# New instruction orders inside a pair of heads, and the second head's row sums spread by TensorE

## What was changed

All five order strings are replaced. In the front, the weights of head 1 are loaded at the very start, TensorE spreads their sums (`spread2`), and head 2's load, sums and transfers are issued in the front. The value block B12 gets a place of its own in `xb` (8 blocks, not 7), and two of the sums of blocks move from `qk32` into a free part of `pT`, so that some waits on T1, T3 and T4 go. The `put` and `get` steps lose a second wait each, and `squares` becomes three slices of f16. The core of the diff:

```diff
 TENSOR_ORDERS = ("""
-    pv1@-1 s3@0 v0@0 s4@0 v1@0 x1@1 s5@0 v2@0 x2@1 s6@0 v3@0 o4@-1 x3@1 s7@0 x4@1 x5@1 o5@-1 x6@1 x7@1 v4@0 o6@-1
-    v5@0 s0@1 pv0@0 s1@1 x1@2 o7@-1 s2@1 v6@0 s3@1 v7@0 o0@0 x2@2 s4@1 o1@0 s5@1 o2@0 pv1@0 s6@1 o3@0 x3@2 s7@1 o4@0
-    x4@2 o5@0 x5@2 x6@2 o6@0 x7@2 o7@0 pv0@1 o0@1 s0@2 o1@1 s1@2 o2@1 s2@2 o3@1""", """
-    y0@2 y1@2 turn4@2 turn5@2 turn6@2 turn7@2 v0@2 v1@2 v2@2 s0@2 v3@2 y2@2 s1@2 y3@2 s2@2 v4@2 s3@2 v5@2 s4@2 v6@2
-    s5@2 v7@2 x1@3 s6@2 x2@3""", "")
+    pv1@-1 s4@0 v0@0 s5@0 v1@0 x3@1 v2@0 s6@0 v3@0 x4@1 s7@0 x5@1 o4@-1 x6@1 o5@-1 x7@1 v4@0 o6@-1 x1@2 v5@0 s0@1
+    x2@2 o7@-1 s1@1 pv0@0 s2@1 v6@0 o0@0 s3@1 o1@0 v7@0 o2@0 s4@1 o3@0 s5@1 pv1@0 s6@1 x3@2 s7@1 o4@0 x4@2 o5@0 x5@2
+    x6@2 o6@0 x7@2 o7@0 pv0@1 x1@3 o0@1 s0@2 o1@1 s1@2 x2@3 o2@1 s2@2 o3@1 s3@2""", """
+    spread2@2 y0@2 y1@2 turn4@2 turn5@2 turn6@2 turn7@2 v0@2 s0@2 v1@2 s1@2 v2@2 v3@2 y2@2 s2@2 y3@2 s3@2 x1@3 v4@2
+    s4@2 x2@3 v5@2 s5@2 x3@3 v6@2 s6@2 v7@2 s7@2""", "")
 VECTOR_ORDERS (the front)
-    nlo0@2 nlo1@2 nlo2@2 nlo3@2 sc1@2 stat4@2 ... sum1@2 sc0@3 y2@2 m1@2 l1@2 sum2@2 ... m6@2 l6@2 part3@2
+    nlo0@2 nlo1@2 nlo2@2 nlo3@2 sc1@2 sc0@3 stat4@2 ... m6@2 l6@2 part3@2 a3@3 v7@2 m7@2 sc0@4 l7@2
 SYNC_ORDERS (the front)
-    lqk0@3 put0@3 get0@3 lo0@2 t0@2 t1@2 t2@2 t3@2
+    lqk0@4 lo0@2 t0@2 put0@4 get0@4 t1@2 t2@2 t3@2 t4@2
@@ the loads at the start
             load_values(sp, 0)
+            load_head(sp, 1, 1)
             for t in range(4, NT):
                 sp.dma_start(res[:, t, :], x_v[:, t, :]).then_inc(x_in[t], 16)
@@ bounds
-                if first:
-                    dve.wait_ge(spread_done, n + 1)
-                    rows = psC[:, 3, n * P:(n + 1) * P]
+                if isinstance(g, int) and (GH * g + j <= 1 or n and g + j // GH == 0):
+                    k = (0, 2)[GH * g + j] if n == 0 else 1
+                    dve.wait_ge(spread_done, k + 1)
+                    rows = psC[:, 3, k * P:(k + 1) * P]
@@ spread
+                n, at, count = ((0, 0, 1), (1, 2, 1), (0, 1, 2))[k]
+                pe.wait_ge(rows_max[n], count)
+                if k == 2:
+                    pe.wait_ge(bounded[0], 1)
+                    pe.wait_ge(bounded[1], 1)
+                nc.tensor.transpose(psC[:, 3, k * P:(k + 1) * P], wmax[:, at:at + 1].to_broadcast([P, P]),
                                     ident[:, :]).then_inc(spread_done, 1)
```

More of the change, by code:

```diff
@@ L21 @@
 HI, LO = 0, 1
-B11, B21, T3, B22, T1, T2, T4 = range(7)
+B11, B21, B12, B22, T1, T2, T3, T4 = range(8)
 A11, A12, S3, S4, S1, S2, A22 = range(7)
@@ L40 @@
 TENSOR_ORDERS = ("""
-    pv1@-1 s3@0 v0@0 s4@0 v1@0 x1@1 s5@0 v2@0 x2@1 s6@0 v3@0 o4@-1 x3@1 s7@0 x4@1 x5@1 o5@-1 x6@1 x7@1 v4@0 o6@-1
-    v5@0 s0@1 pv0@0 s1@1 x1@2 o7@-1 s2@1 v6@0 s3@1 v7@0 o0@0 x2@2 s4@1 o1@0 s5@1 o2@0 pv1@0 s6@1 o3@0 x3@2 s7@1 o4@0
-    x4@2 o5@0 x5@2 x6@2 o6@0 x7@2 o7@0 pv0@1 o0@1 s0@2 o1@1 s1@2 o2@1 s2@2 o3@1""", """
-    y0@2 y1@2 turn4@2 turn5@2 turn6@2 turn7@2 v0@2 v1@2 v2@2 s0@2 v3@2 y2@2 s1@2 y3@2 s2@2 v4@2 s3@2 v5@2 s4@2 v6@2
-    s5@2 v7@2 x1@3 s6@2 x2@3""", "")
-SCALAR_ORDERS = ("""
[L48 to L54, removed]
@@ L56 @@
-VECTOR_ORDERS = ("""
[L57 to L64, removed]
+    pv1@-1 s4@0 v0@0 s5@0 v1@0 x3@1 v2@0 s6@0 v3@0 x4@1 s7@0 x5@1 o4@-1 x6@1 o5@-1 x7@1 v4@0 o6@-1 x1@2 v5@0 s0@1
@@ new lines @@
+    x2@2 o7@-1 s1@1 pv0@0 s2@1 v6@0 o0@0 s3@1 o1@0 v7@0 o2@0 s4@1 o3@0 s5@1 pv1@0 s6@1 x3@2 s7@1 o4@0 x4@2 o5@0 x5@2
+    x6@2 o6@0 x7@2 o7@0 pv0@1 x1@3 o0@1 s0@2 o1@1 s1@2 x2@3 o2@1 s2@2 o3@1 s3@2""", """
+    spread2@2 y0@2 y1@2 turn4@2 turn5@2 turn6@2 turn7@2 v0@2 s0@2 v1@2 s1@2 v2@2 v3@2 y2@2 s2@2 y3@2 s3@2 x1@3 v4@2
+    s4@2 x2@3 v5@2 s5@2 x3@3 v6@2 s6@2 v7@2 s7@2""", "")
+SCALAR_ORDERS = ("""
+    r1@0 e6@-1 h6@-1 r0@1 e7@-1 h7@-1 qk2@0 pv0@-1 qk3@0 snap0@1 qk1@0 e0@0 h0@0 e1@0 h1@0 mx0@2 e2@0 h2@0 e3@0 h3@0
+    e4@0 v0@0 pv1@-1 h4@0 qk0@1 e5@0 v1@0 v2@0 h5@0 v3@0 e6@0 h6@0 e7@0 mx0@3 r0@2 h7@0 qk1@1 qk2@1 mx1@2 qk3@1 v4@0
+    v5@0 snap0@2 e0@1 h0@1 e1@1 h1@1 pv0@0 e2@1 v6@0 h2@1 e3@1 h3@1 v7@0 e4@1 h4@1 qk0@2 e5@1 h5@1 pv1@0""", """
+    nhi0@2 nhi1@2 mx1@2 nhi2@2 nhi3@2 mx0@3 keep0@2 keep1@2 keep2@2 keep3@2 r1@2 root1@2 r0@3 y0@2 vhi0@2 vhi1@2
+    y1@2 nhi4@2 nhi5@2 nhi6@2 nhi7@2 keep4@2 keep5@2 keep6@2 keep7@2 v0@2 e0@2 h0@2 v1@2 e1@2 h1@2 v2@2 v3@2 y2@2
+    e2@2 h2@2 y3@2 part0@2 e3@2 h3@2 mx0@4 part1@2 snap0@3 v4@2 e4@2 h4@2 v5@2 e5@2 h5@2 part2@2 v6@2 part3@2 e6@2
+    h6@2 v7@2 r0@4 e7@2 h7@2""", "")
@@ new lines @@
+VECTOR_ORDERS = ("""
+    m0@0 o0@-1 m1@0 l0@0 o1@-1 l1@0 a2@1 o2@-1 m2@0 m3@0 l2@0 l3@0 o3@-1 m4@0 m5@0 pv1@-1 l4@0 a3@1 v0@0 v1@0 v2@0
+    l5@0 m6@0 rv0@0 a4@1 v3@0 m7@0 a5@1 l6@0 sc0@2 o4@-1 a6@1 a7@1 o5@-1 l7@0 v4@0 o6@-1 v5@0 m0@1 l0@1 a2@2 m1@1
+    o7@-1 l1@1 pv0@0 m2@1 o0@0 m3@1 l2@1 o1@0 v6@0 l3@1 v7@0 m4@1 o2@0 m5@1 sc1@2 l4@1 o3@0 l5@1 pv1@0 m6@1 a3@2
+    m7@1 o4@0 sc0@3 l6@1 a4@2 o5@0 a5@2 a6@2 a7@2 o6@0 l7@1 pv0@1 o7@0""", """
+    nlo0@2 nlo1@2 nlo2@2 nlo3@2 sc1@2 sc0@3 stat4@2 stat5@2 stat6@2 stat7@2 scale1@2 apply4@2 apply5@2 apply6@2
+    apply7@2 y0@2 y1@2 nlo4@2 nlo5@2 nlo6@2 nlo7@2 v0@2 m0@2 sum0@2 l0@2 v1@2 m1@2 sum1@2 l1@2 v2@2 v3@2 y2@2 m2@2
+    l2@2 y3@2 part0@2 m3@2 l3@2 part1@2 v4@2 m4@2 l4@2 a2@3 sum2@2 v5@2 m5@2 l5@2 sum3@2 part2@2 v6@2 m6@2 l6@2
+    part3@2 a3@3 v7@2 m7@2 sc0@4 l7@2""", "")
@@ L66 @@
 SYNC_ORDERS = ("""
-    t2@-1 t3@-1 t4@-1 put0@1 t5@-1 t6@-1 lqk0@2 get0@1 t7@-1 t0@0 put0@2 t1@0 t2@0 t3@0 t4@0 lo0@0 get0@2 t5@0 lv0@2
-    t6@0 lqk0@3 t7@0 put1@2 t0@1 t1@1 lo0@1 get1@2""", """
-    lqk0@3 put0@3 get0@3 lo0@2 t0@2 t1@2 t2@2 t3@2""", "")
+    put1@0 put0@1 t0@-1 get1@0 t1@-1 get0@1 t2@-1 t3@-1 lo0@-1 t4@-1 t5@-1 t6@-1 lqk0@2 t7@-1 t0@0 put0@2 t1@0 t2@0
+    get0@2 t3@0 t4@0 lqk0@3 t5@0 lv0@2 t6@0 lo0@0 t7@0""", """
+    lqk0@4 lo0@2 t0@2 put0@4 get0@4 t1@2 t2@2 t3@2 t4@2""", "")
@@ L71 @@
 POOL_ORDERS = ("""
-    sum0@1 wv2@0 qk0@1 qk2@1 wqk0@2 qk1@1 wo0@0 qk3@1 sum0@2 qk0@2 wv0@2 wo0@1 qk2@2 qk1@2 wv1@2 qk3@2 wqk0@3""", """
+    sum0@1 qk0@1 wv2@0 wqk0@2 qk2@1 qk1@1 qk3@1 wo0@0 sum0@2 wv0@2 wv1@2 qk0@2 wqk0@3 wo0@1 qk2@2 qk1@2 qk3@2""", """
     wqk0@2 wk0@2 wv0@2 wv1@2 wqk0@3 sum0@3""", "")
@@ L78 @@
 NB = 4
-BANKS = "301201230123012012301230123012301230123012"
+BANKS = "301230123012301201230120123012301230123012"
 FFN_CHAINS = ([(0, n) for n in range(4)] + [(1, n) for n in range(4)] + [(0, n) for n in range(4, 8)]
@@ L258, in build @@
         wmax = sb("wmax", [P, 3], F32)
-        squares = sb("squares", [P, 2 * 512], F32)
+        squares = sb("squares", [P, 3, 2 * 512], F16)
         wrow = sb("wrow", [P, 3, P], F32)
@@ L265, in build @@
         w_all = sb("w_all", [P, 3, DC, D], F32R)
-        with nc.sbuf_tensor("xb", [P, 7, 2, 2, CH], F16) as xb, nc.sbuf_tensor("pT", [P, 2, BLOCKS, P], F16) as pT:
+        with nc.sbuf_tensor("xb", [P, 8, 2, 2, CH], F16) as xb, nc.sbuf_tensor("pT", [P, 2, BLOCKS, P], F16) as pT:
             pass
@@ L273, in build @@
                for t in (pT[:, 1, 32:64, :], pT[:, 1, 0:32, :])]
-        t32 = [t[:, :, :].rearrange("p (k c) s -> p k c s", c=2) for t in (xn, qk32)]
+        t32 = [xn[:, :, :].rearrange("p (k c) s -> p k c s", c=2),
+               pT[:, 1, 64:96, :].rearrange("p a s -> p (a s)").bitcast(F32).rearrange("p (k c s) -> p k c s", k=2, c=2)]
         X11, X21, X12, X22 = (x32[k // 2][:, k % 2] for k in range(4))
@@ L311, in build @@
         turn_go = sem("turn_go")
-        queue_go = sem("queue_go")
         max_go = sem("max_go")
@@ L381, in build @@
         T_SUMS = ((XT3, X12, X22), (XT2, X11, XT3), (XT1, X12, X11), (XT4, X21, XT2))
-        T_PARTS = ((T2, XT2), (T1, XT1), (T4, XT4), (T3, XT3))
+        T_PARTS = ((T2, XT2), (T3, XT3), (T1, XT1), (T4, XT4))
         T_READY = {T2: 2, T1: 3, T3: 1, T4: 4}
@@ L404, in rows_to_dram @@
             at = 2 if n else j % 2
[L405 to L412, removed]
+            (wait_pair if n else wait)(q, rows_max[n], g, 1, j, 1)
             q.dma_start(wmax_dram[at:at + 1, :].rearrange("a p -> p a"), wmax[:, at:at + 1]) \
@@ L418, in rows_from_dram @@
             at = 2 if n else j % 2
[L419 to L426, removed]
+            (wait_pair if n else wait)(q, rows_out[n], g, 16, j, 0 if n else -16)
             q.dma_start(wrow[:, at, :], wmax_dram[at, :].partition_broadcast(P)).then_inc(rows_in[n], 16)
@@ L470, in sync_steps @@
                         if isinstance(g, int) and GH * g + j == 1 and n == 0:
-                            sp.wait_ge(t32_done, 4)
+                            sp.wait_ge(t_lo, 4)
                         sp.dma_start_transpose(pT[:, j % 2, rows_of(n), :], p16[:, n % 4, 0:2 * (n + 1) * P]) \
@@ L662, in sum_hi_part @@
                 act.wait_ge(t32_done, T_READY[block])
-                if block == T3:
-                    act.wait_ge(plain_done, 4)
-                    act.wait_ge(done["v"], NT)
                 nc.scalar.activation(xb[:, block, HI, :, :], src, ACT.Copy).then_inc(t_hi, 1)
@@ L691, in row_squares @@
```

(30 more changed lines are left out.)

## The program it belongs to

```python
x = L0_attn_hidden_states                       # (1, 1024, 512)
h = layernorm(x)
q = (h @ wq).reshape(B, S, 32, 192)[..., :128]  # only 128 of 192 are used
k, v = per head from (h @ wkv)
probs = softmax(causal(q k^T * 192 ** -0.5))
x = x + (probs @ v).reshape(B, S, 4096) @ wo
x = x + ffn(layernorm(x))      # three products with +1/-1 matrices, relu between
```

## Baseline

| | |
|---|---|
| median of 3 runs | 1177.06 us (1173.53 to 1177.54) |
| the profiled execution | 1173.75 us, span 1171.9 us |
| mean granted TensorE clock | 0.987 of full speed |
| TensorE busy | 1092.5 us, 93% of the span |
| VectorE busy | 895.7 us, 76% |
| ScalarE busy | 677.0 us, 58% |
| GpSimd busy | 677.7 us, 58% |
| TensorE busy from 30 to 60 us | 19.90 of 30 us, clock 0.85 |
| TensorE busy from 60 to 90 us | 15.57 of 30 us, clock 0.78 |
| TensorE busy from 600 to 664 us | 62.35 of 64 us, clock 1.00 |

### One profiled run, no edit

One profiled execution on the slowest core, in us unless ns is written; L12 is line 12 of the kernel. 1 busy time (PEld: TensorE's weight loads), 2 busy tenths in 40 slices (PEclk: granted clock), 3 DMA queues, 4 the chain that ended last, 5 costly groups with the idle time before them and its releaser, 6 DMA issues. The chain is left out here.

```text
span 1171.9 us, 22406 instructions
## 1 busy us (share of the span) xinstructions
PE 1092.5 (93%) x6216; PEld 655.7 (56%) x6216; DVE 895.7 (76%) x1799; ACT 677.0 (58%) x1335; POOL 677.7 (58%) x694
## 2 busy tenths in 40 slices
PE   4658999999999999999999999999999999999898
PEld 3424555656556565656555565656555565655577
DVE  6556778787878787887878787887877787886873
ACT  5446565656566565656566556656566556655453
POOL 2406766656666766656666756656666756655400
PEclk9878999999999999999999999999999999999999
DMA  3126574646554474645554474545654474644601
GB/s 125 28 70 112 99 125 85 126 102 125 98 113 87 98 128 83 123 104 125 101 115 82 101 130 83 122 103 123 107 112 76 102 130 83 117 91 83 118 1 72
DMA packets 367800, 117.41 MB, mean 100 GB/s; under 512 B 313248, under 2 KB 361632, under 8 KB 367776
## 3 DMA queue, kind: packets, MB, share of 16 engines
q1 hardware_dynamic: 367776, 117.12, 50.9%
HBM read 39.45 MB, written 2.12 MB: 35 GB/s over the span
## 5 line engine op out<-in xcount | busy, mean ns | idle before, releaser
L1113 PE MATMUL psC<-xb,wqk 128*128 128x512 f16 x1350 | 323.7, 383 | 6.4 <-ACT x L671 4.1
L978 DVE CUSTOM_DVE_ANT_0 psS<-psS,mask,undo_qk 128x128 f32<-128x128 f32 (+7 forms) x256 | 210.9, 824 | 117.3 <-PE psS L1113 103.7
L549 POOL TENSOR_TENSOR qkT<-qk,qkT 128x512 f16<-128x512 f32 x124 | 143.1, 1159 | 246.5 <-ACT qkT L712 246.5
L1113 PE MATMUL psC<-wos,attn 128*128 128x512 f32 x768 | 249.7, 435 | 28.5 <-DVE attn L968 26.8
L719 ACT ACTIVATE psS<-psS,negmax 128x128 f32<-128x128 f32 (+7 forms) x256 | 182.6, 713 | 136.4 <-DVE negmax L978 134.2
L1113 PE MATMUL psS<-qkT 128*128 128x512 f16 (+3 forms) x1152 | 232.5, 330 | 24.4 <-DVE p L985 12.0
L985 DVE SCALAR_TENSOR_TENSOR p<-psS,p 128x128 f16<-128x128 f32 (+7 forms) x256 | 192.6, 753 | 42.3 <-ACT p L727 40.8
L1113 PEld LDWEIGHTS psC<-xb,wqk 128*128 128x128 f16 x1350 | 123.9, 98 | 162.2 <-issue 34.0
L1231 PE MATMUL psC<-pT,v 128*128 128x512 f16 (+3 forms) x1152 | 199.5, 328 | 0.8 <-DMA pT<-p 0.6
L1001 DVE SCALAR_TENSOR_TENSOR res<-psC,rinv,res 128x512 f32<-128x512 f32 x256 | 189.3, 744 | 6.9 <-DVE rinv L992 3.3
L1113 PE MATMUL psC<-wvs,xb 128*128 128x256 f16 x1536 | 190.5, 275 | 0.0
(11 more groups left out here) (90 smaller groups left out, 925.4 us busy)
## 6 DMA issues: line engine op xcount, KB each, us to landing
raw<-in_L_attn_wkv SPq DMA_DIRECT2D x64, 256.0 KB, 3.5
raw<-in_L_attn_wq SPq DMA_DIRECT2D x32, 256.0 KB, 3.5
raw<-in_L_attn_wo SPq DMA_DIRECT2D x32, 256.0 KB, 4.0
pT<-p SPq DMA_TRANSPOSE x256, 4.3
wrow<-wmax_rows SPq DMA_DIRECT2D x46, 64.0 KB, 3.4
res<-in_L_attn_hidden_states SPq DMA_DIRECT2D x8, 256.0 KB, 5.7
out<-res SPq DMA_DIRECT2D x8, 256.0 KB, 2.0
raw<-in_L_ffn_k SPq DMA_DIRECT2D x3, 256.0 KB, 4.5
```

The costliest lines, as they stand in the source:

```text
L549: nc.gpsimd.tensor_tensor(lo, qk32[:, AT[n], :], hi, ALU.subtract) \
L978: nc.vector.tensor_tensor_reduce(row, row, mask[:, S - width:S], undo_qk[:, j % 2:j % 2 + 1], 3e38, ALU.add, ALU.min, negmax[:, n:n + 1]). ...
L1113: last = nc.tensor.matmul(out_ap, w, x, start=k == 0, stop=k == len(terms) - 1)
```

## Timing with the edit

Change in run time: -1.1%.

The changed kernel takes 1162.49 us, the median of 4 runs (1161.33 to 1162.77), against 1175.93 us of the kernel before, measured beside it. The ratio is 0.9885, with a 95% interval of 0.9865 to 0.9906: faster by 1.15%, 13.4 us by the medians. The profiled executions, 1171.9 us before and 1160.7 us after, are 11.2 us apart, and these 11.2 us can be placed. (The kernel before scatters, from 1173.5 to 1177.5 us in its four runs, and the one profiled, 1173.75 us, is near the lower end; hence 11.2 and not 13.4 us.)

A forecast was written before the change was run, and what follows sets the result against it. The prediction took TensorE to bound the loop, and the chain of head 0's softmax and head 1's weights the front. From 1177 us it took 12 for the loop and 11 for the front: 1154 us, range 1140 to 1171.

The forecast's parts named there:

- the forecast of the loop: Loop over pairs: the new order hides up to 20 us of TensorE waiting, of which 12 us are counted as gain.
- x1 between pv0 and o0: Second head of each pair: a next-head product, some 1.47 us of matmuls, makes TensorE's 1.56 us wait for split attention nearly vanish.
- some of them should wait half a microsecond: Loop: steps the new order brings closer, such as pv0 and o0 of the first head, wait anew; 12 of 20 us remain.
- The front: Before the loop: early sums of heads 1 and 2 remove TensorE idle times of 6.88 and 11.25 us; 11 of 18.1 us counted.
- Both waits of VectorE for sums through DRAM: Front: waits of 5.57 us for head 1, which goes, and 8.06 us for head 2, which should go.
- The delay of a microsecond or two: Front: the earlier load of head 1 delays four tiles of x by a microsecond or two.
- The end: End of the kernel: its time stays within a microsecond or two.
- strongest way to a slower kernel: Loop: new bank plan and closer steps cost TensorE 2.5 us more waiting per pair, 37 us over 15 pairs, giving 1203 us.

## Afterwards

### Why the time was right and its reasons half wrong

The prediction was 1154 us with a range of 1140 to 1171 us; the measured 1162.5 us lies in it, and the direction was right. The forecast gain was 23 us, 12 from the loop and 11 from the front. The main cause of the measured gain is the front: with the new front and the old loop the kernel took 1165.5 us, 8.5 us under the 1174.0 us of the kernel before beside it, and the trace of the changed kernel is 7.3 us ahead in the first pair of heads, of 11.2 us at the end. Of the rest, 3 us come from the last pair, and under 1 us from the 14 periods between. So the time lies in the range with 23 us forecast and about half of that measured: the forecast of the loop failed, 12 us against nothing, and that of the front was too high.

**The loop: the mechanism was right, the sum was wrong.** The step said that x1 between pv0 and o0 covers a wait of 1.56 us in each pair, and that closer neighbours elsewhere would give back a part, so that 12 us remain. The first half is shown: with x1 moved out of that gap, and its copy on ScalarE with it, the wait of 1.56 us came back, the period rose from 65.76 to 67.06 us and the time to 1182.1 us. One size in it was too high: x1 was counted with the 1.47 us of its record, but the step behind it can start 1.11 us after it, so that some of the wait was left. The term that failed is "some of them should wait half a microsecond", for which 8 of the 20 us were set aside, 0.57 us a pair: four new waits of 0.17 to 0.73 us came to 1.73 us a pair. With 0.62 us left of the old wait that is 2.35 us in place of some 2.2 us before, and the period went from 65.72 to 65.76 us. The longest of them, 0.73 us, is x1 of the next pair's first head, which the new order put ahead of the moment when GpSimd has its weights split (it would have started at 607.6 us, the weights were ready at 608.3 us). With that one product put one step later the period fell to 65.13 us and the time to 1153.6 us. So the forecast of 1154 us is what the change would have given without this one wait; that the two numbers agree is chance, as other terms were off too.

The equal periods before and after looked like a limit elsewhere, another engine or a ring of waits at 65.7 us. The kernel with that one product a step later rules that out: with nothing changed but this and two banks, the period fell 0.63 us below it.

**The front: right in kind, 11 us forecast, 7.3 us measured.** Both waits of VectorE for sums through DRAM (5.57 and 8.06 us) went, as forecast. With head 1's sums sent through DRAM again, the wait was 5.42 us and the kernel 5.0 us slower than the changed one; with head 2's sums taken back into the loop, 9.0 us slower. These 5.0 and 9.0 us are not shares of the 7.3 us, as together they are more: under the new order a product x1 of head 2 stands ahead of head 1's first scores, and with late sums TensorE waited 15.31 us for the weights of that product, where it had idled 11.25 us in the kernel before. The delay of a microsecond or two that was forecast for four tiles of x did not show: VectorE started on them at 20.02 us, 19.88 us before. What the step left out is the DMA queue. Head 2's put and get, the transfers that take its sums through DRAM, now in the front, stood in the queue before the transposes of tiles 1 to 4. The put could not start before 48.26 us, the get not before 55.80 us, and ScalarE waited 2.67 us for a buffer that a transpose had to free. With two transposes moved ahead of the put and one between put and get, the kernel took 1159.7 us, 2.8 us less, and the front stood 10.7 us ahead of the kernel before: the forecast 11 us, but for the queue.

**The end: a change within a microsecond or two was forecast, 3.2 us were measured.** With the old loop and the new front, the kernel lost its 3 us only after pv0 of the second head in the fifteenth pair. In the last pair there are no products for a next pair. The step that waits for GpSimd in every other pair is then missing, while the old order's waits of 1.56 us for the split attention and of 1.59 us for a PSUM bank at o6 are gone. From pv0 of the fifteenth pair to pv0 of the last it took 60.14 us before and 56.63 us after. With x1 moved out of its gap this stretch took 57.95 us, so 1.3 us of the gain are x1's; with the product that waits for GpSimd moved, it took 56.65 us, so that wait is indeed missing here. The rest is read from the traces and was not tried by itself.

The forecast "strongest way to a slower kernel", 2.5 us more waiting per pair, was the right place to look: the new waits were 1.73 us a pair, but they took the place of what the old wait lost and were not added to it.

### What to carry to other kernels

When an order is changed to cover the longest wait of a loop, look at each step that moves forward and compare the moment at which it will now start with the moment at which its operands are ready; here four steps that came 0.2 to 0.7 us too early cost 1.7 us a pair, all that hiding the old wait gave. Measure a loop by the start of one and the same step in two iterations, and each pair of neighbours by start to start: busy time and waits together did not show that the gain was gone. A small transfer whose issue waits on something should not stand in a queue ahead of transfers that are already due: here that cost 2.8 us.

### What the runs showed of the hardware that was not expected

The put of 128 sums, 512 bytes, took long: in the front it was issued at 48.26 us, and the get, next in the queue and waiting only for its landing, at 55.80 us, 7.5 us later; in the kernel before it was 8.1 us (30.30 to 38.43 us); the get of 64 KB landed after a median of 4.6 us. The Trainium skill, "DMA: Bandwidth & Descriptors", section "Anatomy of one DMA — SWDGE (gpsimd) path", gives a fixed cost of about 2 us for a transfer on GpSimd's path, and says that the confirmation can take surprisingly long when the target is HBM. These are transfers of the other path, and the measured 7.5 us is some four times that figure.

The records of TensorE hid waits of up to half a microsecond: a wait that moved starts apart by 0.73 us was listed with 0.58 us, one of 0.62 us with 0.27 us, and those of 0.48, 0.35 and 0.17 us not at all.
